# Filling gather buffers with rows of s by transfers, and adding d's rows onto them inside the gathers

**Profiler page.** The page is one execution under the profiler, slowest core; times in us unless marked ns, Lnnn a source line. Parts: engine busy times, 40 slices in busy tenths (PEclk is TensorE's granted clock), DMA queues, the critical chain, the costliest instruction groups (busy, mean ns, idle before and its releaser), DMA issues.

```text
span 1050.8 us, 15639 instructions
## 1 busy us (share of the span) xinstructions
PE 867.9 (83%) x5550; PEld 599.0 (57%) x5551; DVE 623.5 (59%) x2280; ACT 539.6 (51%) x962; POOL 230.3 (22%) x302
## 2 busy tenths in 40 slices
PE   6566766746756679999999989995989999999995
PEld 5455655645755345544444444443767777777774
DVE  6989899879734561110111140134588898989895
ACT  4877777646624350000000022224688888888885
POOL 1777667777760200000000000030000000000000
PEclk9656675655658789999999999996989999999998
DMA  5444344523220315323332300010001010010101
GB/s 178 131 133 133 88 129 129 111 72 92 50 71 21 72 48 173 102 84 115 120 100 81 120 21 23 0 40 1 1 21 42 22 42 30 33 42 22 42 2 41
DMA packets 31663, 72.87 MB, mean 69 GB/s; under 512 B 7008, under 2 KB 14688, under 8 KB 29408
## 3 DMA queue, kind: packets, MB, share of 16 engines
q1 hardware_dynamic: 24528, 56.64, 16.7%
q0 software_dynamic: 7056, 15.22, 6.4%
HBM read 61.35 MB, written 10.49 MB: 68 GB/s over the span
## 4 chain that ended last, share of the span: by engine, by line
PE 59%; DVE 17%; ACT 9%; issue 8%; POOL 4%; DMA 2%; SPq 0%; DVEq 0%; ACTq 0%; POOLq 0%
PE psum L799 20%; PE psum L933 7%; PE psum L813 5%; POOL pool_high L473 4%; PE psum L944 4%; PE psum L623 3%; PE psum L921 3%; DVE masked_scores L1434 2%; ACT masked_scores L1754 2%; DVE pool_low L1094 2%; DVE pool_low L1069 2%; PE psum L571 2%; PE psum L765 2%; ACT diag L1584 1%; DVE pool_low L1063 1%
## 5 line engine op out<-in xcount | busy, mean ns | idle before, releaser
L473 POOL DMA_INDIRECT pool_high<-d_rows_dram,column x216 | 209.6, 970 | 95.8 <-issue 61.3
L799 PE MATMUL psum<-adjT,pool_low 128*128 128x512 f32 x384 | 166.3, 592 | 0.0
L933 PE MATMUL psum<-ident,masked_scores 128*128 128x128 f32 x1024 | 134.0, 280 | 9.5 <-ACT pool_low L1750 3.4
L623 PE MATMUL psum<-diag,pool_high 128*128 128x128 f32 x324 | 75.9, 415 | 73.7 <-ACT pool_high L1588 57.5
L1754 ACT ACTIVATE masked_scores<-masked_scores,pool_high 128x2048 f32<-128x2048 f32 x64 | 128.8, 2013 | 14.9 <-DVE pool_high L1434 14.9
L933 PEld LDWEIGHTS psum<-ident,masked_scores 128*128 128x128 f32 x1024 | 112.3, 141 | 30.2 <-issue 6.4
L799 PEld LDWEIGHTS psum<-adjT,pool_low 128*128 128x128 f32 x384 | 72.3, 190 | 87.5 <-issue 87.5
L623 PEld LDWEIGHTS psum<-diag,pool_high 128*128 128x128 f32 x324 | 67.1, 308 | 81.8 <-ACT pool_high L1588 44.3
L1645 ACT ACTIVATE pool_low<-psum 128x512 f32<-128x512 f32 x24 | 13.9, 592 | 173.9 <-PE psum L758 173.9
L1355 DVE SCALAR_TENSOR_TENSOR pool_low<-psum,pool_low 128x512 f32<-128x512 f32 x12 | 8.3, 691 | 157.2 <-PE psum L799 157.2
L921 PE MATMUL psum<-k_stack,q_stack 128*128 128x512 f32 x256 | 84.2, 433 | 8.1 <-DVE pool_high L1434 7.2
(11 more groups left out here) (291 smaller groups left out, 1557.3 us busy)
## 6 DMA issues: line engine op xcount, KB each, us to landing
pool_high<-in_adj_dram SPq DMA_DIRECT2D x16, 1024.0 KB, 5.3
pool_high<-in_adj_dram SPq DMA_DIRECT2D x32, 512.0 KB, 5.2
penalties_in<-penalties_dram SPq DMA_DIRECT2D x16, 512.0 KB, 3.3
penalties_dram<-penalties_low SPq DMA_DIRECT2D x16, 256.0 KB, 2.3
penalties_dram<-penalties_high SPq DMA_DIRECT2D x16, 256.0 KB, 4.9
pool_high<-d_rows_dram,column POOLq DMA_INDIRECT x216
d_rows_dram<-adjT SPq DMA_DIRECT2D x4, 256.0 KB, 2.8
out_dram<-pool_low SPq DMA_DIRECT2D x4, 256.0 KB, 2.8
```

The lines of the kernel that those rows point to most:

```text
L473: gp.indirect_dma_start(out=gath[:, u % RING, j, :], out_offset=None, in_=d_rows, in_offset=bass.IndirectOffsetOnAxis(ap=column_for(n)[:, ...
L623: ins = pe.matmul(psum[:, 2 + n % 2, 0:PT], rows, scale, start=first, stop=last, skip_group_check=True)
L799: ins = pe.matmul(psum[:, 4 + n % 2, :], term_rows[k - 1][:, m, :], adjT[:, m, BANK * q:BANK * q + BANK], start=m == 0, stop=m == NT - 1)
L933: ins = pe.transpose(psum[:, 4 + n % 3, PT * j:PT * j + PT], masked[:, i % MASKS, PT * m:PT * m + PT], eye)
```

**Starting point.**

| | us |
|---|---|
| median of 3 runs | 1051.65 (1051.07 to 1054.05) |
| profiled execution, its own time | 1052.53 |
| its span | 1050.8 |
| PE busy | 867.9 (83%) |
| DVE busy | 623.5 (59%) |
| ACT busy | 539.6 (51%) |
| POOL busy | 230.3 (22%), of it 209.6 in gathers |

**Computes.**

```python
def _L0_gnn_ref(node_feats, adj, msg_w, msg_b, upd_w, upd_b, ln_w, ln_b):
    D = node_feats.shape[-1]
    s = node_feats @ msg_w[:, :D].T
    d = node_feats @ msg_w[:, D:].T
    messages = jax.nn.gelu(s[:, None, :] + d[None, :, :] + msg_b, approximate=False)
    aggregated = jnp.einsum('ijd,ij->id', messages, adj)
    combined = jnp.concatenate([node_feats, aggregated], axis=-1)
    new_feats = combined @ upd_w.T + upd_b
    h = jax.nn.gelu(new_feats, approximate=False) + node_feats
    ...
x = _layernorm(x + _L0_gnn_ref(x, adj, ...), axis=-1)
x = _layernorm(x + _L1_gnn_ref(x, adj, L1_gnn_theta), axis=-1)
x = _layernorm(x + _L2_gnn_ref(x, adj, ...), axis=-1)
x = _layernorm(x + _L3_gnn_ref(x, adj, ...), axis=-1)
```

**Change tried.** A new function `fill` on the sync engine's queue writes the unit's rows of s, repeated for each slot, into the ring buffer as soon as the unit that held it is summed; for a spill job it also waits for the record. The gathers wait for the fill and add d's rows onto the buffer (`compute_op=ALU.add`). ScalarE waits for the gathers instead of VectorE's add. The fills stand in the same queue as the loads of adj. `TAKEN` gives the number of units that ScalarE and TensorE handle in each step in place of the sums of `FEEDS`; `TAKEN` differs from them in some steps.

```diff
--- before.py
+++ after.py
@@ -55,12 +55,9 @@
 FIRST = [sum(len(job) for job in UNITS[:n]) for n in range(NJ + 1)]
 JOB_OF = [n for n in range(NJ) for _ in UNITS[n]]
 RING = 4
-FEEDS = (...
-STEPS = len(FEEDS)
-FED = [sum(sum(points) for points in FEEDS[:n]) for n in range(STEPS + 1)]
+TAKEN = (0, 3, 2, 3, 3, 2, 1, 3, 3, 4, 1, 3, 4, 2, 3, 1, 3, 3, 2, 6, 2, 2, 2, 2)
+STEPS = len(TAKEN)
+FED = [sum(TAKEN[:n]) for n in range(STEPS + 1)]
 ENDS = [next(step for step in range(STEPS) if FED[step + 1] >= FIRST[n + 1]) for n in range(NJ)]
 PICK_WORDS, COLUMN_WORDS = 384, 96
 
@@ -276,7 +273,8 @@
         s_picked, s_to, s_scat, s_sadd = sem("spill_picked"), sem("spill_targets"), sem("spill_scattered"), sem("spill_added")
         s_late, s_foldp, s_foldf, s_erp, s_erased = sem("flags_of_tile"), sem("split_flags_folded"), sem("split_flags"), sem("flag_rows"), sem("flagged_rows_erased")
         s_gath = [sem(f"gathered{i}") for i in range(RING)]
-        s_add, s_gelu, s_diag, s_unit, s_aggc = sem("s_added"), sem("unit_gelu"), sem("diag_made"), sem("unit_summed"), sem("agg_tile_copied")
+        s_fill = [sem(f"filled{i}") for i in range(RING)]
+        s_gelu, s_diag, s_unit, s_aggc = sem("unit_gelu"), sem("diag_made"), sem("unit_summed"), sem("agg_tile_copied")
         s_flagp, s_counts = sem("flag_prefix"), sem("loop_counts_ready")
         s_hot, s_pickp, s_picki, s_asel = sem("pick_hot"), sem("picked_product"), sem("picked_ready"), sem("adj_rows_gathered")
         s_twin, s_spick, s_ahi, s_alo = sem("twin_identity"), sem("picked_s_product"), sem("adj_rows_high"), sem("adj_rows_low")
@@ -339,6 +337,10 @@
 
             return column[:, COLUMN_AT[n]:COLUMN_AT[n] + base_slots(n)]
 
+        def landed(u):
+
+            return s_gath[u % RING], 16 * sum(SIZES[u % RING:u + 1:RING])
+
         def fed_in(step):
 
             return range(FED[step], FED[step + 1])
@@ -379,11 +381,32 @@
             for i, (a, b) in enumerate(zip(PIECES[:-1], PIECES[1:])):
                 sp.dma_start(split_in[32 * i:32 * i + 32, 0:(b - a) // PT, :],
                              adj[0:SPLIT_ROWS, a:b].rearrange("p (m c) -> p m c", c=PT)).then_inc(s_split_in, 16)
-            for m in range(2, NT):
-                sp.wait_ge(s_tp, NQ * (m - 1))
-                sp.wait_ge(s_ext, TILE_JOBS[m - 2] + 1)
-                sp.wait_ge(s_count, COUNTED.index(TILE_JOBS[m - 2]) + 1)
-                load_adj(m)
+
+            def fill(u):
+
+                n = JOB_OF[u]
+                kind, i = JOBS[n]
+                if u >= RING:
+                    sp.wait_ge(s_unit, u - RING + 1)
+                if kind == SPILL:
+                    sp.wait_ge(s_recd, i + 1)
+                added = s_rows[:, i, :] if kind == TILE else s_split if kind == SPLIT else s_spill
+                sp.dma_start(gath[:, u % RING, 0:SIZES[u], :],
+                             added.rearrange("p (o d) -> p o d", o=1).to_broadcast([PT, SIZES[u], PT])).then_inc(s_fill[u % RING], 16)
+
+            sp.wait_ge(s_sA, NQ + 1)
+            for u in range(RING):
+                fill(u)
+            for n in range(STEPS):
+                m = TILE_JOBS.index(n) + 2 if n in TILE_JOBS else NT
+                if m < NT:
+                    sp.wait_ge(s_tp, NQ * (m - 1))
+                    sp.wait_ge(s_ext, n + 1)
+                    sp.wait_ge(s_count, COUNTED.index(n) + 1)
+                    load_adj(m)
+                for u in fed_in(n):
+                    if u + RING < len(SIZES):
+                        fill(u + RING)
 
             sp.wait_ge(s_aggc, NJ)
             sp.dma_start(updw_in, upd_w).then_inc(s_w2, 16)
@@ -467,12 +490,11 @@
                 gp.wait_ge(s_ext, n + 1)
                 k = 0
                 for u in range(FIRST[n], FIRST[n + 1]):
-                    if u >= RING:
-                        gp.wait_ge(s_unit, u - RING + 1)
+                    gp.wait_ge(s_fill[u % RING], 16 * (u // RING + 1))
                     for j in range(SIZES[u]):
                         gp.indirect_dma_start(
                             out=gath[:, u % RING, j, :], out_offset=None, in_=d_rows,
-                            in_offset=bass.IndirectOffsetOnAxis(ap=column_for(n)[:, k:k + 1], axis=0)
+                            in_offset=bass.IndirectOffsetOnAxis(ap=column_for(n)[:, k:k + 1], axis=0), compute_op=ALU.add
                         ).then_inc(s_gath[u % RING], 16)
                         k += 1
 
@@ -1006,38 +1028,16 @@
                                            ALU.subtract, ALU.mult)
                 ins.then_inc(ready, 1)
 
-            def feeder(step):
-
-                points, units = iter(FEEDS[step]), iter(fed_in(step))
-
-                def feed():
-                    for _ in range(next(points)):
-                        feed_unit(next(units))
-                return feed
-
-            def landed(u):
-
-                ve.wait_ge(s_gath[u % RING], 16 * sum(SIZES[u % RING:u + 1:RING]))
-
-            def feed_unit(u):
-
-                kind, i = JOBS[JOB_OF[u]]
-                landed(u)
-                rows = gath[:, u % RING, 0:SIZES[u], :]
-                added = s_rows[:, i, :] if kind == TILE else s_split if kind == SPLIT else s_spill
-                ve.tensor_tensor(rows, rows, added.rearrange("p (o d) -> p o d", o=1).to_broadcast([PT, SIZES[u], PT]),
-                                 ALU.add).then_inc(s_add, 1)
-
             def wait_arenas(n):
 
                 if PICK_AFTER[n] is not None:
                     ve.wait_ge(s_diag, FIRST[PICK_AFTER[n] + 1])
                     ve.wait_ge(s_picked, sum(k <= PICK_AFTER[n] for k in TILE_JOBS))
                 if COLUMN_AFTER[n] is not None:
-                    for u in range(max(FED[n], FIRST[COLUMN_AFTER[n]]), FIRST[COLUMN_AFTER[n] + 1]):
-                        landed(u)
-
-            def extract(n, feed, meanwhile):
+                    for u in range(max(FIRST[COLUMN_AFTER[n]], FIRST[COLUMN_AFTER[n] + 1] - RING), FIRST[COLUMN_AFTER[n] + 1]):
+                        ve.wait_ge(*landed(u))
+
+            def extract(n, meanwhile):
 
                 kind, t = JOBS[n]
                 m = COUNTED.index(n)
...
@@ -1191,8 +1184,6 @@
             ve.tensor_copy(xT_split.rearrange("p (o r) -> p o r", o=4),
                            xT[:, 0:SPLIT_ROWS].rearrange("p (o r) -> p o r", o=1).to_broadcast([PT, 4, SPLIT_ROWS])).then_inc(s_fold, 1)
             for n in range(NJ):
-                feed = feeder(n)
-
                 def meanwhile():
                     if n >= 1 and JOBS[n - 1][0] == TILE:
                         if n == 1:
...
@@ -1280,15 +1270,9 @@
 
             ve.wait_ge(s_tp, NQ * NT)
             make_pick_hot(0)
-            for step in range(NJ, STEPS):
-                feeder(step)()
-                for k in SPILL_JOBS:
-                    if ENDS[k] == step - 1:
-                        add_spilled(k)
-                if step == NJ:
-                    take_rows(0)
+            take_rows(0)
             for k in SPILL_JOBS:
-                if ENDS[k] == STEPS - 1:
+                if ENDS[k] >= NJ - 1:
                     add_spilled(k)
             ve.wait_ge(s_sadd, spill_count(len(GROUPS)))
             erase_flagged()
@@ -1583,7 +1567,7 @@
                         else:
                             ins = ac.activation(diag[:, u % 2, j, :], eye, ACT.Copy, scale=scale)
                     ins.then_inc(s_diag, 1)
-                    ac.wait_ge(s_add, u + 1)
+                    ac.wait_ge(*landed(u))
                     rows = gath[:, u % RING, 0:SIZES[u], :]
                     ac.activation(rows, rows, ACT.Gelu).then_inc(s_gelu, 1)
                     if u + 1 == FIRST[n + 1]:
```

More of the change, by code:

```diff
@@ L57 @@
 RING = 4
-FEEDS = ((0, 0, 0, 0, 0, 0, 0, 0, 0, 0), (2, 0, 1, 0, 0, 0), (1, 1, 0, 1, 0, 0), (1, 0, 1, 0, 1, 0), (0, 1, 0, 1, 0, 0),
[3 rows of a table removed]
-STEPS = len(FEEDS)
-FED = [sum(sum(points) for points in FEEDS[:n]) for n in range(STEPS + 1)]
+TAKEN = (0, 3, 2, 3, 3, 2, 1, 3, 3, 4, 1, 3, 4, 2, 3, 1, 3, 3, 2, 6, 2, 2, 2, 2)
+STEPS = len(TAKEN)
+FED = [sum(TAKEN[:n]) for n in range(STEPS + 1)]
 ENDS = [next(step for step in range(STEPS) if FED[step + 1] >= FIRST[n + 1]) for n in range(NJ)]
@@ L1066, in extract @@
                     d_with_bias()
-                feed()
                 for g in range(segs):
@@ L1097, in extract @@
                         settle(ins)
-                    if k % 8 == 7 and k + 1 < deep:
-                        feed()
                 if kind == TILE and t == 0:
@@ L1205, in _ @@
                     meanwhile()
-                    feed()
                     copy_record(n)
                 else:
-                    extract(n, feed, meanwhile)
+                    extract(n, meanwhile)
                 for k in SPILL_JOBS:
```

**Forecast.** The prediction took GpSimd's issuing of 216 gathers to bound the gather stage. Ring waiting of +7 to +14 us, a start about 1 us later and 2 to 3 us less at the end were summed to +6 us: 1058 us, range 1041 to 1092.

**After the run.** The kernel now needs 10.6% more time.

The changed kernel takes 1165.97 us (median of 4 runs, 1159.22 to 1168.2) against 1052.85 us for the kernel before beside it: ratio 1.1057, 95% interval 1.1032 to 1.1082. It is slower by some 113 us, far outside the predicted range of 1041 to 1092 us. The profiled execution has a span of 1165.9 us (before: 1050.8 us).

The account below looks back on a forecast made before the run.

Parts of the forecast that it names:

- this assumption: Gather stage: a gather with an add costs GpSimd the same 1.25 us; each 0.1 us more would add 21.6 us.
- the likeliest case: Whole kernel: 1058 us, +6 us, with adding gathers at the same 1.25 us; slower was given 0.55.
- GpSimd's issuing, and not VectorE: Gather stage, about 26 to 307 us: 216 gathers spaced 1.25 us make 270 us of issue; VectorE doesn't pace GpSimd.
- more waiting for the ring: Ring buffers in the gather stage: 0.5 to 1 us more GpSimd waiting in some 14 tile steps, +7 to +14 us.
- as the prediction had feared: Fills' queue: a fill can stand behind a 1 MB load of adj, which takes 5.3 us to landing.
- the gain at the end: End of the gather stage: 2 to 3 us less where the add's delay set the end.
- the +6 us that it gave: Whole kernel: the stated sum of more ring waiting, later start and gain at the end, to 1058 us.
- 11.2 us in 12 waits: Old kernel's gather stage: GpSimd's waiting for the ring; less the normal 0.3 us each, about 7.6 us.
- a later start: Start of the gather stage: begins about 1 us later.
- The strongest way to the other side: Ring: slots free early enough to hide fills; 7.6 us of waiting and about 1.5 us at the tail go, 1043 us; faster 0.33.

**Why the prediction was wrong.**

**The main cause, and the step that failed.** The prediction assumed that a gather with an add costs GpSimd the same 1.25 us from one gather to the next as a plain one. It costs 1.85 us. GpSimd issues 216 gathers one behind another with hardly a gap, so its instruction time went into the end almost undiminished: 970 to 1555 ns, +126.2 us, for a slowdown of 113 us. This is the main cause of the measured time, and two runs show it. With the add option taken off the gathers and all else of the change kept, the kernel took 1063.14 us and the gather 954 ns; with the option put on the gathers of the old kernel, which has no fills, it took 1173.04 us and the gather 1576 ns. The prediction had named this assumption and its price, 21.6 us for each 0.1 us, which at 0.585 us gives 126 us; it failed in giving the assumption no weight in the likeliest case and too little in the range, whose upper end of 1092 us left room for only 0.16 us. No row of the kernel before has a gather that adds, so the profile could not give its cost, while the kernel was most sensitive to just that number.

**What in the gather costs the time.** It isn't the bytes: in the changed kernel with rows of 256 bytes in place of 512 the gather still took 1551 ns and the kernel 1166.64 us. Nor is it a queue that fills up: the second gather of the stage took 1.56 us and the last 1.54 us. It goes with the instruction and with the rows it describes: 1555, 1424 and 1358 ns for 128, 64 and 32 rows with the add, 954 and 914 ns for 128 and 64 without. By the lines through these points, an estimate, about 0.42 us of the add's surplus of 0.60 us is fixed for each gather and 0.18 us goes with its 128 rows. The packet counts move with the rows. A gather with the add makes 16 packets and one more for each row, (31,248 - 144) / 216 = 144 for 128 rows; without it, (7,056 - 144) / 216 = 32 for 128 rows and for 64 alike (144 packets of the queue belong to other work by this count, which fits all the runs). The sizes agree: the changed kernel moved 70,944 packets under 2 KB and 11,264 of 2 to 8 KB, and with the add taken off 43,296 and 14,720, so for each gather 128 small packets stand in place of 16 large ones, which is one row of 512 bytes in each against 8 rows in each. With rows of 256 bytes, 27,648 packets (128 a gather) moved under 512 bytes. That GpSimd's extra time is the writing of those packets is an inference: the per-row third of the surplus fits it, while what the fixed 0.42 us is spent on stays open. The Trainium skill, DMA: Bandwidth & Descriptors, section SWDGE vs HWDGE vs iDMA, says that for transfers issued from GpSimd its own cores compute the descriptors in software, that accumulating during a transfer is for GpSimd alone, and that a packet has preferably 4096 bytes or less. The packets here agree with the last, at 4096 bytes without the add and 512 with it; no run here shows what GpSimd computes meanwhile.

**What bounds the stage.** The prediction took GpSimd's issuing, and not VectorE, to pace it. Right in the main: in the old kernel GpSimd was busy 209.6 us and in "issue" 61.3 us of the 283.9 us from its first gather to its last. VectorE was relieved (590.6 us busy in the whole span against 623.5), but that could start gathers earlier only where a buffer came free sooner, and GpSimd had waited for buffers only 13.1 us in all. But the other engines stood close behind: the chain on the page before puts 4% of the span on the gathers and 17% on VectorE, and the chain of the changed kernel 24% on the gathers. So the runs show what slower gathers cost; they don't show that faster ones would have gained as much. TensorE's granted clock was lower as well between 26 and 308 us, 0.55 on average against 0.60 (both mostly at 1.2 GHz, the lower of its two levels), but its matmuls on the units waited 127.1 us for ScalarE's Gelu (57.5 us before), and ScalarE for the gathers, so the clock did not pace the stage.

**The ring and the fills.** The prediction charged 7 to 14 us of more waiting for the ring, because each buffer must now be filled between its unit's sum and the next gather. In the changed kernel that term came out with the other sign, -8.8 us: gathers spaced 1.85 us give a buffer half as long again to be summed and filled, and GpSimd never waits. The mechanism itself is real and shows when gathers are fast again. Without the add option but with the fills, the nine gathers that waited started 2.7 to 7.6 us after their fill's issue, where one traced handover in the old kernel took 0.28 us. All nine fills were issued while a load of adj was still under way on the same queue, as the prediction had feared, and the more of the load was left, the later the gather started: 2.7 to 3.6 us after the fill's issue with 1.0 to 1.5 us left, 7.6 us with 6.0 us left. GpSimd stood idle 21.6 us more, and the kernel was 10.4 us slower than before (ratio 1.0112, interval 1.0082 to 1.0141). So the estimate of the ring's waiting was too low in itself by 8 to 15 us, and the gain at the end too low too (6.9 us where 2 to 3 were charged). The prediction's terms, +7 to +14, +1 and -2 to -3, add up to +5 to +13 us and not to the +6 us that it gave; this sum belonged to a kernel with plain gathers, where +10.4 us was measured. It also read the old kernel's waits for the ring as 11.2 us in 12 waits and left out two more, 1.9 us together, which stand under another line of matmuls (13.1 us in 14). How much of the 10.4 us is the fills' alone and how much the new split of the units over the steps (`TAKEN`) was not tried apart.

**Start and end of the stage.** The prediction charged 1 us for a later start, and the first gather did start 1.0 us later. That is luck: in the six kernels with the same fills it started between 25.1 and 26.8 us, on both sides of the old kernel's 25.66 us. From the last gather's start to the work behind the stage it took 15.4 us in place of 19.5 us, a gain of 4.0 us where 2 to 3 were charged for the adds. The adds alone don't explain it. In the old kernel the last four adds on VectorE began 1.85 to 3.9 us after the last gather's start, and TensorE was still making other products until 10.9 us after it; in the changed kernel these products ended 1.2 us after it. With plain gathers and the fills the end took 12.6 us: the same 32 matmuls took 3.73 us there, at a granted clock of 0.97 from 326 to 339 us (nearly all at 2.4 GHz), and 4.87 us in the changed kernel, at 0.79 from 426 to 442 us (in part at 1.2 GHz), where TensorE had stood waiting for the last gathers.

**The strongest way to the other side** (without VectorE's add in between, buffers come free so much earlier that the fills hide in it, and the kernel takes 1043 us) did not occur even with plain gathers: 1063.14 us.

**What to carry to other kernels.**

Before work is moved from an engine that isn't the limit into another engine's instructions, find the engine that paces the stage and ask what the move does to the time of its instructions; 0.6 us on each of 216 gathers outweighed 60 adds of 0.4 to 0.75 us on VectorE, with which only the 4 us at the end of the stage went. An option of an instruction that the trace doesn't contain has an unknown price: multiply the count by a plausible surplus, and let the range hold it. An extra transfer in the turn of a ring is free only as long as the ring has slack, and slack depends on the pace of the issuer: behind gathers spaced 1.85 us the fills made GpSimd wait nowhere, at 1.25 us the kernel with them, and with the new split of the units, was 10.4 us slower.

**What the runs showed of the hardware that was not expected.**

- An indirect gather that adds cost GpSimd about 1.29 us and 2.0 ns a row; one that overwrites, by its two points, 0.87 us and 0.6 ns a row. The time didn't depend on the bytes in a row (1555 ns with 512, 1551 ns with 256).
- With the add the queue of GpSimd's transfers counted one packet for each row besides 16 a gather; without it, 32 packets whether 128 or 64 rows were gathered.
- Cutting a gather's rows to a quarter saved GpSimd only 0.2 of 1.55 us: the count of instructions mattered, far less their size.
- A fill of 128 to 256 KB from one place of SBUF to another landed a median of 3.1 us after its issue (2.3 to 6.8 us) in the run with plain gathers, though both ends lie in SBUF. The slow ones stood behind a 1 MB load of adj on the same queue: with 4.6 and 6.0 us of the load left a fill took 6.1 and 6.8 us.
